# A transformer layer on eight cores: key/value blocks of 512 tokens, with the next block's layer norm issued between the products of this one

**Trace summary.** The page is one execution under the profiler, slowest core; times in us unless marked ns, Lnnn a source line. Parts: engine busy times, 40 slices in busy tenths (PEclk is TensorE's granted clock), DMA queues, the critical chain, the costliest instruction groups (busy, mean ns, idle before and its releaser), DMA issues.

```text
span 5645.6 us, 45332 instructions; the slowest of 8 cores (5625.8 to 5645.6 us)
## 1 busy us (share of the span) xinstructions
PE 3505.1 (62%) x13866; PEld 1381.7 (24%) x13866; DVE 2406.1 (43%) x2292; ACT 1030.1 (18%) x1135; POOL 934.0 (17%) x1019
## 2 busy tenths in 40 slices
PE   0188028803870386048887566666666699945999
PEld 0033013301330132013332111112111134412444
DVE  4610551055105510551111788888888822243000
ACT  2001200120012001200000444445444400000000
POOL 0011001100110011001110333233332322201221
PEclk9699559856985698569998878888788899977999
DMA  5444544445455655454543100000000088844887
GB/s 141 143 58 56 146 136 54 61 144 136 54 82 115 139 57 86 123 120 68 70 68 65 35 23 23 23 1 23 23 23 1 1 141 147 142 123 99 148 144 135
DMA packets 460898, 476.52 MB, mean 84 GB/s; under 512 B 53152, under 2 KB 381120, under 8 KB 459328
## 3 DMA queue, kind: packets, MB, share of 16 engines
q0 software_dynamic: 339680, 171.36, 25.9%
q1 hardware_dynamic: 102784, 260.08, 15.8%
q10 hardware_dynamic: 18176, 41.95, 2.2%
HBM read 585.87 MB, written 58.72 MB: 114 GB/s over the span
## 4 chain that ended last, share of the span: by engine, by line
PE 49%; DVE 38%; ACT 6%; issue 4%; DMA 1%; DVEq 1%; ACTq 1%; POOL 0%; SPq 0%; POOLq 0%
PE psd L447 41%; DVE dacc L725 14%; DVE xsq L402 4%; DVE buf_h L403 4%; DVE dacc L744 4%; DVE qacc L344 3%; DVE sacc L335 3%; ACT xsq L339 3%; DVE pbuf L714 2%; DVE tab L478 1%; DVE tab L476 1%; PE psd L427 1%; PE psd L489 1%; PE psd L689 1%; DVEq L140 1%
## 5 line engine op out<-in xcount | busy, mean ns | idle before, releaser
L447 PE MATMUL psd<-buf_h,wring 128*128 128x512 bf16 x8192 | 1873.8, 392 | 2.8 <-DVE zrow L923 2.8
L447 PEld LDWEIGHTS psd<-buf_h,wring 128*128 128x128 bf16 x8192 | 820.1, 101 | 1056.4 <-issue 164.3
L725 DVE TENSOR_TENSOR dacc<-dacc,pbuf 128x512 f32<-128x512 f32 x816 | 781.5, 958 | 100.6 <-ACT pbuf L702 16.8
L672 PE MATMUL psd<-pbuf,vbuf 128*128 128x512 bf16 x1152 | 425.5, 425 | 414.1 <-DVE dacc L725 414.0
L702 ACT ACTIVATE pbuf<-psd 128x1024 bf16<-128x1024 f32 x576 | 590.0, 1024 | 376.7 <-PE psd L689 347.9
L304 POOL DMA_DIRECT2D wring<-wkv_s x256 | 189.7, 743 | 1991.1 <-PE psd L447 1960.2
L365 PE MATMUL psd<-sacc,c_ocol 128*1 128x512 f32 x24 | 20.4, 950 | 724.9 <-DVE qacc L344 704.3
L447 PE MATMUL psd<-buf_at,wring 128*128 128x512 bf16 x2048 | 447.4, 381 | 2.3 <-DMA wring<-wo_s 2.3
L725 POOL TENSOR_TENSOR dacc<-dacc,pbuf 128x512 f32<-128x512 f32 x272 | 348.9, 1283 | 390.5 <-ACT pbuf L702 381.3
L689 PE MATMUL psd<-qbuf,kbuf 128*128 128x512 bf16 x1152 | 350.0, 426 | 36.8 <-DMA qbuf<-q_scr 23.9
L497 ACT CAST kstage<-psd 128x512 bf16<-128x512 f32 x128 | 75.0, 586 | 1629.8 <-PE psd L491 1629.8
(11 more groups left out here) (100 smaller groups left out, 1961.6 us busy)
## 6 DMA issues: line engine op xcount, KB each, us to landing
xroll<-xT SPq DMA_DIRECT2D x256, 512.0 KB, 4.5
wring<-wkv_s POOLq DMA_DIRECT2D x256, 256.0 KB, 4.4
xroll<-x_ownT SPq DMA_DIRECT2D x96, 512.0 KB, 4.7
wring<-wq_s POOLq DMA_DIRECT2D x128, 256.0 KB, 4.7
wring<-wo_s POOLq DMA_DIRECT2D x128, 256.0 KB, 5.1
xroll<-x_scr SPq DMA_DIRECT2D x64, 512.0 KB, 4.8
wring<-wup_s POOLq DMA_DIRECT2D x128, 256.0 KB, 4.9
x_scr<-x1buf ACTq DMA_DIRECT2D x32, 512.0 KB, 7.1
```

What stands on the lines that cost most here:

```text
L447: t.matmul(u, wslice(sl, j2, o2), rhs_fn(c2, t2), start=f, stop=l),
L672: t.matmul(psd[2 + g3][:, q3 * 512:(q3 + 1) * 512], vbuf[:, s2 * 4096 + k2 * 128: s2 * 4096 + (k2 + 1) * 128], pbuf[:, pc:pc + 512], start ...
L725: v.tensor_add(dacc[:, q4 * 512:(q4 + 1) * 512], dacc[:, q4 * 512:(q4 + 1) * 512], pbuf[:, pc:pc + 512]), inc=ctr)
```

**Old kernel.**

- time, median of 3: 5664.29 us (5648.98 to 5828.53)
- the profiled execution's own time: 5647.14 us
- its span, slowest core (core 7): 5645.6 us (cores 5625.8 to 5645.6)
- mean granted TensorE clock: 0.813 to 0.817
- TensorE products busy: 3505.1 us (62%)
- VectorE busy: 2406.1 us (43%)
- ScalarE, GpSimd busy: 1030.1 us (18%), 934.0 us (17%)
- chain that ended last: PE 49%, DVE 38%, ACT 6%

**Computes.**

```python
x = x + attn(layernorm(x))   # x: (2, 4096, 4096) f32; 32 heads of 128, 8 k/v heads, rope, causal
x = x + ffn(layernorm(x))    # h @ W_up.T, plus a rank-8 update of the expert with the largest logit

# attn
qkv = h @ w_qkv.T + b_qkv    # q: 4096 columns, k and v: 1024 each
q, k = apply_rope(q), apply_rope(k)
out = softmax(q @ k.T / sqrt(128), causal) @ v
out = out @ w_o.T + b_o
```

**Patch.** A block is now 512 tokens wide, so there are eight. `buf_h` is used as two halves, one for the block that is projected and one for the next. The layer norm becomes a generator, whose steps (one tile each) are issued three at a time between the chunks of the running projection, from the fourth chunk of each group on; whatever is left is issued at its end. In the last block the steps are those of the core's own tokens, with the first half of their second pass; the other half follows alone. A chunk serves 8 products, and accumulators lie in `psd[0]` and `psd[1]`, since the finalising chain uses `psd[2]` and `psd[3]`. Total x read and the number of products stay the same.

```diff
-BLK = 1024
+BLK = 512
...
-    def proj_stream(src_h, nog, rhs_fn, bias, epilogue, extra_acc=None):
+    def proj_stream(src_h, nog, rhs_fn, bias, epilogue, extra_acc=None,
+                    th_count=2, bg=None, init_guards=None):
...
+        def bg_step(k):
+            nonlocal bg
+            if bg is None:
+                return
+            try:
+                for _ in range(k):
+                    next(bg)
+            except StopIteration:
+                bg = None
...
+            if th_count == 2:
+                units = {(ot, th): psd[2 * pp + ot][:, th * 512:(th + 1) * 512]
+                         for ot in range(2) for th in range(2)}
+            else:
+                units = {(ot, 0): psd[pp][:, ot * 512:(ot + 1) * 512] for ot in range(2)}
...
             for sci in range(8):
                 gi, slot, cwt = load_chunk(src_h, og * 8 + sci)
                 P.wait("tensor", cwt[0], cwt[1])
-                if sci == 2 and pend:
-                    for fn in pend:
-                        fn()
-                    pend = []
-                tvc = None
+                if sci == 2:
+                    flush()
+                if sci >= 3:
+                    bg_step(3)
...
+        flush()
+        bg_step(1000000)
+        return guards
...
+    def ln_chain(src_fn, dst_fn, width=1024, te_guard=None):
+        for y in ln_stats(src_fn, width):
+            yield
+        for y in ln_finalize(width):
+            yield
+        bc = holder_fin[0]
+        for y in h_pass(src_fn, dst_fn, bc, width, te_guard):
+            yield
...
     kv_written = 0
+    proj_end = {}
+    a_guards = None
+    drain(ln_chain(src_a(0), dst_a(0), 512))
+    h_ready = holder_h[0]
+    own_bc = [None]
     for blk in range(NBLK):
         b0 = blk * BLK
...
-        ln_stats(src_fn)
-        bc_ready = ln_finalize()
-        hdone = h_pass(src_fn, lambda ct: buf_h[:, ct * 1024:(ct + 1) * 1024], bc_ready)
-        P.wait("tensor", cV, hdone)
+        sl = blk % 2
+        P.wait("tensor", cV, h_ready)
         if kv_written > 0:
             P.wait("scalar", dscr, kv_written * 16)
...
+        if blk < NBLK - 1:
+            bg = ln_chain(src_a(blk + 1), dst_a(blk + 1), 512,
+                          te_guard=proj_end.get(blk - 1))
...
+        a_guards = proj_stream(h_wkv, 8, rhs, (c_bkv, lambda og, ot: og * 256 + ot * 128),
+                               blk_epi, th_count=1, bg=bg, init_guards=a_guards)
+        proj_end[blk] = cT.n
+        h_ready = holder_h[0]
...
-    ln_stats(srco)
-    bc_ready = ln_finalize()
-    hdone = h_pass(srco, lambda ct: buf_h[:, ct * 1024:(ct + 1) * 1024], bc_ready)
+    drain(h_pass(lambda ct: h_xown[128 * ct:128 * (ct + 1), 512:1024],
+                 lambda ct: buf_h[:, ct * 1024 + 512:(ct + 1) * 1024],
+                 own_bc[0], width=512, te_guard=proj_end[NBLK - 1], bc_off=512))
+    hdone = holder_h[0]
     P.wait("tensor", cV, hdone)
```

More of the change, by code:

```diff
@@ L312, in build_program, with load_x @@
     _xi = [0]
-    def load_x(src_ap):
+    def load_x(src_ap, width=1024):
         xi = _xi[0]
@@ L320, in load_x, with xtw, ln_stats @@
             P.wait("sync", ctr, val)
-        wt = P.on("sync", lambda s, d=xroll[:, slot * 1024:(slot + 1) * 1024], a=src_ap:
+        wt = P.on("sync", lambda s, d=xroll[:, slot * 1024:slot * 1024 + width], a=src_ap:
                   s.dma_start(d, a), inc=dxs[slot])
         return xi, slot, (dxs[slot], wt)
+    def xtw(slot, width):
+        return xroll[:, slot * 1024:slot * 1024 + width]
     def xt(slot):
         return xroll[:, slot * 1024:(slot + 1) * 1024]
-    def ln_stats(src_fn):
+    def ln_stats(src_fn, width=1024):
         for ct in range(NCT):
-            xi, slot, xw = load_x(src_fn(ct))
+            xi, slot, xw = load_x(src_fn(ct), width)
             P.wait("vector", xw[0], xw[1])
             if ct == 0:
-                P.on("vector", lambda v, sl=slot: v.tensor_copy(sacc[:, :], xt(sl)))
+                P.on("vector", lambda v, sl=slot, w=width: v.tensor_copy(sacc[:, 0:w], xtw(sl, w)))
             else:
-                P.on("vector", lambda v, sl=slot: v.tensor_add(sacc[:, :], sacc[:, :], xt(sl)))
+                P.on("vector", lambda v, sl=slot, w=width: v.tensor_add(sacc[:, 0:w], sacc[:, 0:w], xtw(sl, w)))
             P.wait("scalar", xw[0], xw[1])
-            if ct > 0:
-                P.wait("scalar", cV, cV.n)
-            sv = P.on("scalar", lambda sc, sl=slot: sc.activation(xsq[:, :], xt(sl), AF.Square), inc=cS)
+            P.wait("scalar", cV, cV.n)
+            sv = P.on("scalar", lambda sc, sl=slot, w=width: sc.activation(xsq[:, 0:w], xtw(sl, w), AF.Square), inc=cS)
             P.wait("vector", cS, sv)
             if ct == 0:
-                vv = P.on("vector", lambda v: v.tensor_copy(qacc[:, :], xsq[:, :]), inc=cV)
+                vv = P.on("vector", lambda v, w=width: v.tensor_copy(qacc[:, 0:w], xsq[:, 0:w]), inc=cV)
             else:
-                vv = P.on("vector", lambda v: v.tensor_add(qacc[:, :], qacc[:, :], xsq[:, :]), inc=cV)
+                vv = P.on("vector", lambda v, w=width: v.tensor_add(qacc[:, 0:w], qacc[:, 0:w], xsq[:, 0:w]), inc=cV)
             x_done[xi] = (cV, vv)
+            yield
     def stat_into(tile_ap, first):
@@ L359, in stat_into, with ln_finalize @@
         return vv, sv
-    def ln_finalize():
+    def ln_finalize(width=1024):
         P.wait("tensor", cV, cV.n)
         P.wait("tensor", cS, cS.n)
-        for hh in range(2):
+        nh = width // 512
+        tv = None
+        for hh in range(nh):
             P.on("tensor", lambda t, h2=hh: t.matmul(
-                psd[0][0:1, h2 * 512:(h2 + 1) * 512], c_ocol[:, :],
+                psd[2][0:1, h2 * 512:(h2 + 1) * 512], c_ocol[:, :],
                 sacc[:, h2 * 512:(h2 + 1) * 512], start=True, stop=True))
@@ L368, in ln_finalize @@
             tv = P.on("tensor", lambda t, h2=hh: t.matmul(
-                psd[1][0:1, h2 * 512:(h2 + 1) * 512], c_ocol[:, :],
+                psd[3][0:1, h2 * 512:(h2 + 1) * 512], c_ocol[:, :],
                 qacc[:, h2 * 512:(h2 + 1) * 512], start=True, stop=True), inc=cT)
+        yield
         P.wait("scalar", cT, tv)
-        P.on("scalar", lambda sc: sc.activation(rows[0:1, 0:1024], psd[0][0:1, :], AF.Copy, scale=1.0 / D))
-        sv = P.on("scalar", lambda sc: sc.activation(rows[0:1, 1024:2048], psd[1][0:1, :], AF.Copy, scale=1.0 / D), inc=cS)
+        P.on("scalar", lambda sc, w=width: sc.activation(rows[0:1, 0:w], psd[2][0:1, 0:w], AF.Copy, scale=1.0 / D))
@@ L374, in ln_finalize @@
+        sv = P.on("scalar", lambda sc, w=width: sc.activation(rows[0:1, 1024:1024 + w], psd[3][0:1, 0:w], AF.Copy, scale=1.0 / D), inc=cS)
         P.wait("vector", cS, sv)
-        P.on("vector", lambda v: v.tensor_mul(bc_negm[0:1, 0:1024], rows[0:1, 0:1024], rows[0:1, 0:1024]))
-        vv = P.on("vector", lambda v: v.tensor_sub(
-            bc_inv[0:1, 0:1024], rows[0:1, 1024:2048], bc_negm[0:1, 0:1024]), inc=cV)
+        P.on("vector", lambda v, w=width: v.tensor_mul(bc_negm[0:1, 0:w], rows[0:1, 0:w], rows[0:1, 0:w]))
@@ L378, in ln_finalize @@
+        vv = P.on("vector", lambda v, w=width: v.tensor_sub(
+            bc_inv[0:1, 0:w], rows[0:1, 1024:1024 + w], bc_negm[0:1, 0:w]), inc=cV)
         P.wait("scalar", cV, vv)
[L379 to L382, removed]
+        P.on("scalar", lambda sc, w=width: sc.activation(bc_negm[0:1, 0:w], bc_inv[0:1, 0:w], AF.Ln, bias=c_eps[0:1, 0:1]))
@@ L383, in ln_finalize @@
+        P.on("scalar", lambda sc, w=width: sc.activation(
+            rows[0:1, 1024:1024 + w], bc_negm[0:1, 0:w], AF.Exp, scale=-0.5))
+        sv = P.on("scalar", lambda sc, w=width: sc.activation(bc_inv[0:1, 0:w], rows[0:1, 0:w], AF.Copy, scale=-1.0), inc=cS)
+        yield
         P.wait("tensor", cS, sv)
-        for hh in range(2):
+        for hh in range(nh):
             P.on("tensor", lambda t, h2=hh: t.matmul(
@@ L390, in ln_finalize, with h_pass, drain @@
                 rows[0:1, 1024 + h2 * 512:1024 + (h2 + 1) * 512], start=True, stop=True), inc=cT)
+        yield
         P.wait("scalar", cT, tv)
[L392 to L396, removed]
+        P.on("scalar", lambda sc, w=width: sc.copy(bc_negm[:, 0:w], psd[2][:, 0:w]))
+        sv = P.on("scalar", lambda sc, w=width: sc.copy(bc_inv[:, 0:w], psd[3][:, 0:w]), inc=cS)
+        holder_fin[0] = sv
+        yield
+    holder_fin = [None]
+    def h_pass(src_fn, dst_fn, bc_ready, width=1024, te_guard=None, bc_off=0):
         P.wait("vector", cS, bc_ready)
+        if te_guard is not None:
+            P.wait("vector", cT, te_guard)
         last = None
         for ct in range(NCT):
-            xi, slot, xw = load_x(src_fn(ct))
+            xi, slot, xw = load_x(src_fn(ct), width)
             P.wait("vector", xw[0], xw[1])
-            P.on("vector", lambda v, sl=slot: v.tensor_add(htmp[:, :], xt(sl), bc_negm[:, :]))
```

(246 more changed lines are left out.)

1 line of the change is left out of this document (removed).

**Predicted.** The prediction took the DMA engines, plus pauses, to bound each keys-and-values block. First norm 115 + 8 x 240 + 50 for the last block + 60 for the last normalisation + 3,190 unchanged gave 5,335 us, range 5,130 to 5,570.

**Outcome.** Run time went down by 4.3%.

The changed kernel takes 5422.47 us in the median of ten runs (5409.81 to 5720.81), the kernel before 5673.4 us beside it (5646.23 to 6013.24); the ratio is 0.9568, with a 95% interval of 0.9545 to 0.9591. In some executions of both kernels, the profiled one of the changed kernel (cores 4 and 5) among them, cores of one die ran slower at a lower granted clock, and the ratio leaves those executions out.

A forecast was written before the change was run, and what follows sets the result against it.

The forecast's parts named there:

- the block of 240 us: Keys-and-values stage: each of eight 512-token blocks was put at 240 us, 205 us of DMA work plus pauses.
- 205 us of DMA work: Per block: 64 weight chunks at 2.3 us plus 58 us for x, if the DMA engines never pause.
- 35 us of pauses: Per block: DMA pauses from TensorE's products queued behind statistics and finalising, and from the wait for stores; 205 becomes 240 us.
- a block turns from TensorE's limit to that of the DMA engines: Keys-and-values projection: eight products take 1.7 us, while their weight chunk costs the DMA engines 2.3 us.
- waits of TensorE behind VectorE's statistics: Within a block: TensorE's products stand in order behind VectorE's statistics and the finalising chain, part of the step to 240 us.
- The price of reading the weights twice: Keys-and-values projection: half-width blocks need 512 weight chunks, not 256, at 2.3 us of DMA work each.
- The first norm: Start of the keys-and-values stage: the first layer norm, half as wide, stays in the open for about 115 us.
- the last block: End of the keys-and-values stage: 50 us more than other blocks, because its norm is 1,024 wide.
- What follows the start of the queries: From the projection of the own tokens, near 2,475 us, to the end: 3,190 us, unchanged.
- TensorE staying at 1.2 GHz: Rival: half-busy TensorE keeps the low clock, blocks take 285 us, the kernel 5,695 us; slower was given 0.07.

**Why the prediction was right, and where its terms were off.**

**The main cause.** The kernel gained 4.3% because the layer norms of the keys-and-values stage, which had held TensorE idle, now run under its products. With the overlap alone taken back, and the narrow blocks kept, the stage ended 389 us later (queries from 2,617 us instead of 2,227 us), 147 us later even than in the kernel before (2,470 us). So the overlap brought 389 us and the narrow blocks took 147 us of it; the difference, about 243 us, is the gain.

**The time and the block of 240 us held, the block partly by luck.** The forecast was 5,335 us, with 5,130 to 5,570 as the range; the kernel took 5,422 us. For a block the prediction took 205 us of DMA work and added 35 us of pauses, for which it had no row. Measured on core 0: 240.5 us for a block, in the mean of six, with the DMA engines 84% busy, 202 us of work. So the number came out of a sum whose larger part turned out not to be what holds the block, and whose smaller part was a guess; core 2 needed 246 us.

**What sets the 240 us was named second and is first.** The prediction said that a block turns from TensorE's limit to that of the DMA engines, and that waits of TensorE behind VectorE's statistics come on top. Here the step failed: the waits hold the block. With half of the weight bytes left out, the DMA engines fell to 58% and TensorE no longer waited for weights at all, but the block still took 227.6 us. With the same bytes and two steps of the norm between chunks instead of three, it took 220 us on core 0, the queries started 190 us earlier, and the kernel took 5231.58 to 5269.56 us. What holds the block is the order: VectorE's rotation of the finished channels stood behind 15 statistics tiles of 2.43 us each, and TensorE waited 80 us in every block for it (483.5 us over six; 285.7 us with two steps), while VectorE was busy for only 3 of a block's last 79 us. TensorE's account of a block closes on it: 143.8 us busy, 80.6 us waiting for the rotation, 3.7 us for weights and some 12 us for the rest are the 240.5 us. With the norm's steps taken out from between the products the wait for the rotation was 7.2 us in a block. Whether 205 us are a floor is not shown: with two steps the DMA engines were 92% busy and waits for weights rose from 22 to 70.5 us over six blocks, but the wait for the rotation was still four times that, and the shortest block was 210 us.

**The price of reading the weights twice did not show in the time, and another price was missed.** The prediction put all of the narrow blocks' cost on the weights, at 2.3 us of DMA work for a chunk; that price held (2.2 us). With no norm between its products, the narrow projection took 139 us for 512 tokens against 306 us for 1,024 before, so it paid nothing for its second reading, though its DMA engines were full. The cost lies in the norm: 150 us for 512 tokens in the open against 244 us for 1,024, so 56 us more for the same 1,024 tokens. A tile of statistics takes 2.43 us on 512 columns and 3.93 us on 1,024, a tile of the second pass 1.59 and 2.66 us; over 32 tiles that makes 30 and 17 of the 56 us. VectorE's sum takes 692 ns on 512 columns and 1,225 ns on 1,024, so 159 ns of each do not shrink with the width, and the exchanges between VectorE and ScalarE come once per tile, however wide. The Trainium skill says that ScalarE's and VectorE's operations have an overhead per instruction, and that larger operations can improve throughput where the engine is saturated (Perfetto Trace Analysis, "Optimizing Scalar/DVE Operations"); these two durations agree with it.

**The first norm was mis-sized.** It was put at 115 us, as half as wide; the first product ran at 177 us on core 0, where it had run at 267 us before, so that even half of that would have been 133 us. Some 22 us go to loading constants, which do not halve, and the tiles do not halve either. These 62 us are the largest part of what the prediction was short: core 0 started the queries at 2,224 us, where the prediction's terms give 2,145 us; the seven blocks to the last, 243.4 us each, add 24 us, and the last block with the rest came 8 us under. What follows the start of the queries had been put at 3,190 us and took 3,162 us on core 0; the slowest of the cores 0 to 3 ended 36 us after core 0, which takes that back.

**Not all cores are alike any more.** The cores' starts of the queries lay within 8 us before and within 44 us after, and the metric takes the slowest: core 2 finished at 5420.8 us, core 0 at 5385.1 us. The prediction had no term for it. With the overlap alone taken back, the starts lay within 5 us again, so the spread comes with the overlap; by what way was not tried.

**The way in which it could have lost.** The prediction named TensorE staying at 1.2 GHz, with blocks of 285 us. That happened only in part: on core 0 the granted clock was 0.69 over a block's statistics and finalising, 0.78 over its second pass and 0.98 over the rest. It fell where TensorE stood waiting (0.56 in the wait of 30.20 us, and 0.50, which is 1.2 GHz, in the 7 us behind it) and came back where products were dense (0.95 in the 13 us after that). TensorE's products were busy 143.8 us a block (862.8 us over six), where they are busy 131.9 us with the norm in the open, so the low clock cost an estimated 12 us of the 240.

**What to carry to other kernels.**

When work is slipped in between the products of another stage, ask what stands behind it on each engine's queue: the steps should be spread over the whole stage, so that nothing that TensorE will want soon queues behind a long run of them. Three or two steps between chunks, with nothing else changed, made 190 us here; one step was not tried. Narrower tiles are not free: price the part that does not shrink by a row of each width, and set it against what the overlap hides.

**What the runs showed that had not been expected.**

A DMA share of 1 was not yet a limit here. With the overlap taken back, the weights' queue moved 16.45 MB in the 139 us of a block's projection, some 63 chunks of 256 KB as written and so 2.2 us apiece, close to the 2.3 us that the share of the whole span had suggested; the DMA engines stood at a share of 1.04, and yet TensorE, at a granted clock of 1.00, did not wait for weights once. Halving the bytes of a queue that kept the DMA engines 84% busy on average bought 13 us in 240 us: an average near full was no sign of a limit, since in the first 105 us of a block the share was 0.62, and GpSimd, which issues the weights' loads, spent 1,169 of the 1,500 us from 430 to 1,930 us (core 2) waiting for TensorE to free the ring.
